# The convolution's kernel moves out of the first stage: tables of powers on GpSimd, block matmuls in the self-attention stage

**Trace summary.** How to read it: one execution, slowest core, us unless ns; L and a number is a source line. 1 busy time by engine, 2 the same in 40 slices (tenths; PEclk the granted TensorE clock), 3 DMA queues, 4 the chain that set the end, 5 groups by cost and what they waited for, 6 DMA issues and landing times.

```text
span 957.8 us, 12047 instructions
## 1 busy us (share of the span) xinstructions
PE 624.1 (65%) x3989; PEld 425.8 (44%) x3994; DVE 662.6 (69%) x1417; ACT 443.8 (46%) x746; POOL 244.1 (25%) x183
## 2 busy tenths in 40 slices
PE   5866500169999998994572238565466086748998
PEld 2355400136666665562331124222144073638997
DVE  3889956967877776763488343999996945236776
ACT  2358636615665655564031024445637230235664
POOL 3046635610000000000335200003430200007996
PEclk9878755558999999998685557877779589768999
DMA  8000393050546555333800400000000009500000
GB/s 211 2 23 3 45 123 46 4 68 7 67 60 77 69 61 69 87 99 113 257 0 0 132 0 1 0 1 0 1 1 0 0 33 427 220 0 1 2 1 12
DMA packets 33867, 55.68 MB, mean 58 GB/s; under 512 B 13417, under 2 KB 28521, under 8 KB 31601
## 3 DMA queue, kind: packets, MB, share of 16 engines
q1 hardware_dynamic: 33744, 54.91, 26.8%
q10 hardware_dynamic: 64, 0.03, 0.0%
HBM read 38.90 MB, written 1.31 MB: 42 GB/s over the span
## 4 chain that ended last, share of the span: by engine, by line
DVE 27%; PE 12%; ACT 4%; issue 4%; POOL 3%; DVEq 0%; ACTq 0%; POOLq 0%
DVE y L1642 6%; DVE EB L1684 3%; POOL prod L1254 3%; PE PS L798 2%; DVE m L1646 2%; DVE h_part L1790 2%; DVE euc L1806 2%; DVE zT L1648 2%; ACT h_part L1021 1%; DVE hw L1807 1%; PE PS L809 1%; DVE euc L1805 1%; PE PS L688 1%; PE PS L855 1%; PE PS L895 1%
## 5 line engine op out<-in xcount | busy, mean ns | idle before, releaser
L1012 ACT ACTIVATE prob<-PS 128x512 f32<-128x512 f32 x256 | 139.0, 595 | 90.5 <-PE PS L593 90.1
L1436 DVE TENSOR_REDUCE mxp<-PS 128x1 f32<-128x1024 f32 x128 | 150.7, 1219 | 27.5 <-PE PS L585 26.6
L593 PE MATMUL PS<-qst,kst 128*128 128x256 f32 x512 | 93.7, 305 | 2.6 <-ACT prob L1012 2.6
L593 PEld LDWEIGHTS PS<-qst,kst 128*128 128x128 f32 x512 | 77.2, 193 | 37.5 <-ACT prob L1012 29.6
L585 PE MATMUL PS<-kst,qst 128*128 128x512 f32 x256 | 81.4, 442 | 1.5 <-DVE mxp L1436 1.5
L574 PE MATMUL PS<-UV 128*16 128x16 f32 x512 | 16.3, 186 | 96.2 <-POOL UV L1225 60.1
L1642 DVE MAX8 y<-Asc 128x8 f32<-128x64 f32 x512 | 65.6, 208 | 15.5 <-ACT Asc L1077 15.3
L1271 POOL TENSOR_TENSOR AM<-AM,EB 128x4096 f32<-128x4096 f32 x4 | 35.5, 8864 | 150.5 <-ACT EB L1102 150.5
L610 PE MATMUL PS<-prob,vst 128*17 128x256 f32 x1024 | 69.3, 389 | 0.9 <-ACT prob L1012 0.9
L1241 POOL MEMSET wraw<- 64x512 f32 x1 | 0.5, 519 | 259.1 <-DVE zT L1499 259.1
L895 PE MATMUL PS<-z_part,gu_part 128*128 128x256 f32 x432 | 61.9, 295 | 5.7 <-POOL gu_part L1281 5.6
(11 more groups left out here) (340 smaller groups left out, 1329.6 us busy)
## 6 DMA issues: line engine op xcount, KB each, us to landing
kst<-k_hi SPq DMA_DIRECT2D x32, 256.0 KB, 6.5
gup<-in_gupT_dram SPq DMA_DIRECT2D x4, 2048.0 KB, 24.0
kst<-k_lo SPq DMA_DIRECT2D x16, 256.0 KB, 8.7
down<-in_downT_dram SPq DMA_DIRECT2D x4, 1024.0 KB, 25.9
ctxn<-in_ctx_dram SPq DMA_DIRECT2D x1, 3072.0 KB, 10.9
ctxT<-in_ctxT_dram SPq DMA_DIRECT2D x4, 512.0 KB, 5.7
opart<-ostage SPq DMA_DIRECT2D x128, 16.0 KB, 2.1
ctxT<-in_ctxT_dram SPq DMA_DIRECT2D x1, 2048.0 KB, 13.5
```

Of the source, the lines that this page charges most:

```text
L593: last = nc.tensor.matmul(bank(4 + j % 2)[:, u * T:(u + 1) * T], kst[:, h // 2 % STACKS, (2 * j + u) * P:(2 * j + u + 1) * P], qst[:, h % ...
L1012: nc.scalar.activation(prob[:, i % BUFS, :], bank(4 + i % 2), ACT.Exp, scale=HD ** -0.5)\
L1436: nc.vector.reduce_max(mxp[:, n, s:s + 1], PS[:, 2 * (s % 2):2 * (s % 2) + 2, :].rearrange("p a b -> p (a b)"), AX).then_inc(S("s_free"), 1)
```

**Timings so far.**

- median of 3 runs: 957.47 us
- the profiled execution's own time: 959.58 us
- its span: 957.8 us
- TensorE busy: 624.1 us (65%)
- VectorE busy: 662.6 us (69%)
- ScalarE busy: 443.8 us (46%)
- GpSimd busy: 244.1 us (25%)
- TensorE in window 60 to 80 us: 11.02 us of 20
- TensorE in window 140 to 160 us: 2.03 us of 20
- TensorE in window 240 to 280 us (the loop over heads): 39.14 us of 40

**Task.**

```python
# part 1: cross-attention, 16 heads of 16, over the 4096 context rows
q, k, v = x @ Wq, context @ Wk, context @ Wv          # per head
out = softmax(q k^T * hd ** -0.5) v ;  x = x + out @ Wo
# part 2: for each token, attention among its 16 heads; part 3: a quantized FFN
# part 4: cross-attention that keeps the top 32 scores of 4096 (4 heads), then FiLM,
#         and a convolution along the tokens with this kernel K:
def s4d(x, log_dt, A_re, A_im, C_re, C_im, D_skip):   # N_STATE = 64
    dt = jnp.exp(log_dt); A = A_re + 1j * A_im; C = C_re + 1j * C_im
    dtA = dt[:, None] * A
    dC = C * (jnp.exp(dtA) - 1.0) / A
    powers = jnp.exp(dtA[:, :, None] * jnp.arange(L))
    K = 2.0 * jnp.einsum('dn,dnl->dl', dC, powers).real
    n = 2 * L
    Kf = jnp.fft.rfft(K, n=n, axis=-1)
    xf = jnp.fft.rfft(x, n=n, axis=1)
    y = jnp.fft.irfft(xf * Kf.T[None], n=n, axis=1)[:, :L]
    return y + x * D_skip
# part 5: a gated scan; part 6: 32 routed experts and a shared one
```

**Patch.** K is now made from two tables, of the powers 0 to 15 of exp(dtA) (`power_v`) and of dC times the powers 0, 16, ..., 240 (`power_u`). VectorE makes the factors (`pw`) in the first stage, and GpSimd doubles the tables by complex multiplications; its program starts on them after the values are projected and the stacks that read the lower half of the keys are loaded, since the tables lie over those keys. In the self-attention stage TensorE multiplies the tables in 64 matmuls of 128 columns behind the projection of q, k and v; of each product of 128 x 128 only the blocks of matching features are used. ScalarE copies the products, and 16 DMAs pick the blocks out, in pieces of 64 bytes, and write them to memory; one DMA reads K back, TensorE turns it, and the spectrum follows. The first stage now has keys (half 0 of all chunks, then half 1), queries and values alone; the scores of the first heads (14 steps) alternate with the 16 fills of the values, and pair 0's stack is loaded when half 0 of the keys is done. The stores of finished heads count on one semaphore per parity of the head. The first search of the top scores in part 4 waits for each 512 scores instead of for all 4096. Some weights are loaded later (`load_weights(5)` behind K).

```diff
--- before
+++ after
...
+        power_u = sb("power_u", [P, 2, LA, DH], F32, tables)
+        power_v = sb("power_v", [P, 2, LA, DH], F32, tables)
...
+            sp.wait_ge(S("kv_low"), CH)
+            for par in range(2):
+                load_stack(0, par)
...
+            for par in range(2):
+                load_stack(1, par)
+            sp.wait_ge(S("pw_ready"), 1)
+            load_masks(STACKS - 1)
+            for par in range(2):
+                load_stack(2, par)
...
-            load(Kt[:, 0, :], K_scratch[0:8].rearrange("a b d -> (a b) d"), "keys2_in")
-            load(Kt[:, 1, :], K_scratch[8:16].rearrange("a b d -> (a b) d"), "keys2_in")
+            sp.wait_ge(S("Kd_kept"), 8)
+            by_entry = K_scratch.rearrange("(h m j) (a b) -> h m a j b", h=2, m=8, a=LA)
+            for half in range(2):
+                for m in range(8):
+                    load(by_entry[half, m], Kd[m:P:8, LA * half:LA * (half + 1), LA * m:LA * (m + 1)], "K_out")
+            sp.wait_ge(S("K_out"), 16 * 16)
+            load(Kn[:, :, :], K_scratch.rearrange("(t p) l -> p t l", p=P), "K_in")
+            load_weights(5)
...
+            for c in range(CH):
+                pe.wait_ge(S(f"ctxT_in{c // 2}"), 32)
+                fill_k(c, 0)
+                if c == 2:
+                    pe.wait_ge(S("wq_in"), 32)
+                    to_features(pe, z, 4, "ln0")
+                if c == 4:
+                    pe.wait_ge(S("zT_kept"), ZT["ln0"])
+                    for m in range(2):
+                        for k in range(2):
+                            last = nc.tensor.matmul(bank(5)[:, m * T:(m + 1) * T], wq[:, k, m * P:(m + 1) * P], zT[:, k, :],
+                                                    start=(k == 0), stop=(k == 1))
+                        last.then_inc(S("q_full"), 1)
+            for c in range(CH):
+                fill_k(c, 1)
...
-            for n in range(16):
-                s = n % 2
-                pe.wait_ge(S("uv_ready"), n + 2)
-                pe.wait_ge(S("K_staged"), n + 1)
-                o = bank(6 + s)[0:LA, 0:LA * LA].rearrange("a (b d) -> a d b", d=LA)
-                for d in range(LA):
-                    last = nc.tensor.matmul(o[:, d, :], UV[:, s, d, 0:LA], UV[:, s, d, LA:2 * LA],
-                                            start=True, stop=True)
-                last.then_inc(S("K_full"), 1)
-                for m in (2 * n + 4, 2 * n + 5):
-                    if m < 16:
-                        fill_v(m)
...
+            first = [(0, s) for s in range(8)] + [(1, s) for s in range(EARLY)]
+            for n in range(16):
+                if n < len(first):
+                    h, s = first[n]
                     pe.wait_ge(S("s_free"), 8 * h + s + 1)
                     scores(h, s)
-                if h == 0:
+                fill_v(n)
+                if n == 9:
                     pe.wait_ge(S("m_ready"), 1)
-                    pe.wait_ge(S("K_staged"), 17)
+                    pe.wait_ge(S("kv_high"), 2 * CH + 7)
                     max_row(0)
+            pe.wait_ge(S("kv_high"), 2 * CH + 16)
+            pe.wait_ge(S("kmask_in"), 16 * 2 * STACKS)
...
+            pe.wait_ge(S("powers"), 2)
+            for q in range(4):
+                for j in range(4 * q, 4 * q + 4):
+                    for c in range(2):
+                        for half in range(2):
+                            ns = slice(NS * half, NS * (half + 1))
+                            if q >= 2:
+                                pe.wait_ge(S("Kd_kept"), 2 * (q - 2) + half + 1)
+                            last = nc.tensor.matmul(bank(4 + 2 * (q % 2) + half)[:, j % 4 * P:(j % 4 + 1) * P],
+                                                    power_u[ns, c].rearrange("k a (m j) -> k (a m) j", j=LA)[:, :, j],
+                                                    power_v[ns, c].rearrange("k b (m j) -> k m b j", j=LA)[:, :, :, j],
+                                                    start=(c == 0), stop=(c == 1))
+                            if j % 4 == 3 and c == 1:
+                                last.then_inc(S("Kd_full"), 1)
+            pe.wait_ge(S("Kd_kept"), 8)
+            pe.wait_ge(S("keys2_in"), 16 * 4)
...
+            pe.wait_ge(S("k1_kept"), CH)
+            pe.wait_ge(S("K_in"), 16)
+            for k in range(2):
+                for t in range(TT):
+                    last = nc.tensor.transpose(bank(4)[:, k * D + t * P:k * D + (t + 1) * P], Kn[:, t, k * P:(k + 1) * P],
+                                               ident[:, :])
+            last.then_inc(S("Kf_full"), 1)
+            pe.wait_ge(S("dft_in"), 32)
+            pe.wait_ge(S("Kf_kept"), 1)
             spectrum(Kt, "Kf_full")
             pe.wait_ge(S("wints"), 1)
-            pe.wait_ge(S("k1_kept"), CH)
-            pe.wait_ge(S("Kf_kept"), 2)
+            pe.wait_ge(S("Kf_kept"), 3)
...
-            def waves(i, j, values=True):
...
-            waves(0, 0)
-            for j in range(1, 4):
-                waves(0, j)
-                stage(j - 1)
-            for j in range(4):
-                waves(1, j)
-                stage(3 + j)
-            with act.Fori(2, 4) as i:
-                for j in range(4):
-                    waves(i, j, False)
-                    stage(i * 4 + (j - 1), (j - 1) % 2)
-            stage(15)
-            act.wait_ge(S("K_out"), 17 * 16)
...
+            for q in range(4):
+                for half in range(2):
+                    g = LA * half + 4 * q
+                    copy(Kd[:, g:g + 4, :], bank(4 + 2 * (q % 2) + half), [("Kd_full", 2 * q + half + 1)], "Kd_kept")
...
+            copy(Kt[:, :, :], bank(4).rearrange("p (k d) -> p k d", k=2), [("Kf_full", 1)], "Kf_kept")
+            for n in range(2):
+                copy(Kf[:, 2 * n:2 * n + 2, :], bank(6 + n), [("Kf_full", 2)], "Kf_kept")
...
-            with pool.Fori(0, 7) as i:
-                chunks(i)
-            chunks(7, True)
...
+            def square(f):
+                re, im = pw[:, f, :], pw[:, f + 1, :]
+                a, b, c = turn[:, 0, 0, :], turn[:, 0, 1, :], turn[:, 1, 0, :]
+                link(nc.gpsimd.tensor_tensor(a, re, re, ALU.mult))
+                link(nc.gpsimd.tensor_tensor(b, im, im, ALU.mult))
+                link(nc.gpsimd.tensor_tensor(c, re, im, ALU.mult))
+                link(nc.gpsimd.tensor_tensor(re, a, b, ALU.subtract))
+                link(nc.gpsimd.tensor_tensor(im, c, c, ALU.add))
+
+            def extend(table, n, f):
+
+                known, new, part = table[:, :, 0:n, :], table[:, :, n:2 * n, :], turn[:, :, 0:n, :]
+                re, im = (pw[:, f + c, :].unsqueeze(1).unsqueeze(1).broadcast_to([P, 2, n, DH]) for c in range(2))
+                link(nc.gpsimd.tensor_tensor(new, known, re, ALU.mult))
+                link(nc.gpsimd.tensor_tensor(part, known, im, ALU.mult))
+                link(nc.gpsimd.tensor_tensor(new[:, 0], new[:, 0], part[:, 1], ALU.subtract))
+                link(nc.gpsimd.tensor_tensor(new[:, 1], new[:, 1], part[:, 0], ALU.add))
+
+            pool.wait_ge(S("pw_ready"), 1)
+            pool.wait_ge(S("fill"), 2 * CH + 16)
+            for n, loaded in enumerate((192, 96, 96)):
+                pool.wait_ge(S(f"kst_in{n}"), loaded)
+            link(nc.gpsimd.memset(power_v[:, 0, 0, :], 1.0))
+            link(nc.gpsimd.memset(power_v[:, 1, 0, :], 0.0))
+            link(nc.gpsimd.tensor_copy(power_v[:, :, 1, :], pw[:, 0:2, :]))
+            for n in (2, 4, 8):
+                square(0)
+                extend(power_v, n, 0)
+            nc.gpsimd.sem_inc(S("powers"), 1)
+            link(nc.gpsimd.tensor_copy(power_u[:, :, 0, :], pw[:, 4:6, :]))
+            for n in (1, 2, 4, 8):
+                if n > 1:
+                    square(2)
+                extend(power_u, n, 2)
+            nc.gpsimd.sem_inc(S("powers"), 1)
...
-            angles(0, 0)
-
-            with dve.Fori(0, 2) as i:
-                for j in range(4):
-                    angles(i, j + 1)
-                    products(i, j)
...
                 a, k8 = Asc[:, n % 3, :], m8[:, n % 2, :]
-                dve.wait_ge(S("A_copied"), CH * (n + 1))
                 for c in range(M // PART):
+                    if n == 0 and c % (512 // PART) == 0:
+                        dve.wait_ge(S("A_copied"), c * PART // 512 + 1)
+                    elif c == 0:
+                        dve.wait_ge(S("A_copied"), CH * (n + 1))
                     last = nc.vector.max(cand[:, 8 * c:8 * c + 8], a[:, PART * c:PART * (c + 1)])
...
```

More of the change, by code:

```diff
@@ L39 @@
 LA = 16
+DH = D // 2
 E = 32
@@ L96, in perceiver_kernel @@
         q_scratch = nc.dram_tensor("q_scratch", [2, P, 2, T], F32).ap()
-        K_scratch = nc.dram_tensor("K_scratch", [LA, LA, D], F32).ap()
+        K_scratch = nc.dram_tensor("K_scratch", [D, T], F32).ap()
         ph1 = ExitStack()
-        qst = sb("qst", [P, 4, T], F32R, ph1)
[L103 to L109, removed]
+        tables = ExitStack()
```

(111 more changed lines are left out.)

243 lines of the change are left out of this document (66 added, 177 removed).

**After the run.** Faster: a run takes 13.9% less time than it did.

The kernel after takes 824.91 us (median of 4 runs, 820.38 to 825.70) against 957.93 us before on the same chip: a ratio of 0.8608 (95% interval 0.8573 to 0.8644). The profiled execution took 820.38 us, its span is 818.5 us, against 957.8 us before.

What follows compares the result with a forecast made beforehand. The prediction took the wait for K before the loop over heads as the bound: 957.5 - 116 (loop's start) + 13 (work behind the loop) - 6 (first search) = 848.5 us; predicted 849 us, range 828 to 878.

Steps and rivals of the forecast that it cites:

- The forecast's first step, the loop's start: Before the loop over heads: its start moves from 207 us to near 91 us, removing 116 us, all on the path.
- the values were reckoned at 33 us: First stage after: values have as many multiplications as the keys, 33 us; the scores between them add some 7 us.
- the charge of 13 us for K's new place in the self-attention stage: Behind the loop: block matmuls delay second keys, exponential and turned weights; TensorE's idle time takes part; 13 us charged.
- Block matmuls of 16 to 30 us: Behind the loop: 64 matmuls of 128 columns take 16 us at the full clock, up to 30 at half.
- such idle time (some 20 us): Behind the loop: some 20 us of TensorE's idle time take part of the added work.
- The exponential on ScalarE, feared to come late: Behind the loop: the block matmuls delay the exponential on ScalarE, within the 13 us charge.
- GpSimd's tables hide: GpSimd's tables, some 80 us at 8.93 us for 2048 elements a lane, hide behind the loop of 240 us.
- the first search gives back what it was said to: First top search overlaps its scores and gives back 6 of 8.22 us.
- the forecast's way to a slower kernel: Tables slow VectorE's maxima by half through the loop and scattered store holds second stage 60 us: some 965 us; slower 0.02.

**Why the kernel is faster, and why the forecast was too high.**

**The main cause: the first stage no longer waits for K, nor stands idle for the loads of its stacks.** The loop over heads starts 123.6 us earlier (its first slot, the first step of scores and weighted values, at 217.7 us before and 94.1 us after), out of 139.3 us between the spans of the two profiled executions. Two causes make it up, each measured alone. With the making of K cut out of the kernel before, and its order left as it was, the first slot came at 139.3 us and the kernel took 886.01 instead of 955.38 us: 69.4 us (76.9 us between the spans of the profiled executions). With the kernel after in a form that projects all values before the first scores (822.66 us), made to issue its masks, stacks and queries only when all keys and values are copied, as before, the first slot went back from 94.2 to 139.7 us and the time to 868.13 us: 45.5 us. The two shifts of the first slot, 78.4 and 45.4 us, add up to the measured 123.6 us within 0.2 us; the two times add up to 114.9 us of the 133.0 us between the medians of before and after. The early loads were measured only in a kernel without K's chain. What they would bring with the chain still there was not tried, and the scores would then still stand behind its last chunk.

What K cost before was a chain through four engines for each of 16 chunks, in which TensorE waited for GpSimd's last product (60.1 us in 13 waits) and three times for ScalarE's copy of an earlier chunk, which waited itself for a store of K (36.2 us). With the stores and the waits for them left out the kernel before took 935.98 us, so 19 of the 69 us were the stores and the rest the chain. The stores ran in the queue of the stacks' loads: one store of 16 KB, issued at 114.5 us right behind six loads of 256 KB for the stacks' masks, landed 12.9 us later, where the quickest took 2.0 us, and the copy that needed its buffer waited 10.9 us. The Trainium skill, "DMA: Bandwidth & Descriptors", section "Queues, rings and completion order", says that each DMA engine consumes the descriptors of a queue in ring order; these waits agree.

**The forecast's first step, the loop's start, was right in mechanism and short in size.** It put the start at 207 us before and 91 us after and took 116 us off. Before was 217.7 us, since the first scores begin at 198.0 us and not near 188 us. After was 94.1 us, and nearly right by some luck: the values were reckoned at 33 us and took 28 us of matmuls, while the scores between them, with their waits, added some 14 us instead of 7. The term measures 123.6 us, 7.6 us more. Its telling gives K alone as what the kernel before waits for, while 45 us of the term are the early loads, which the forecast timed for the kernel after without naming them as a gain.

**The step that failed most: the charge of 13 us for K's new place in the self-attention stage.** Block matmuls of 16 to 30 us, with what they delay, were taken to lie partly on the path. The 64 block matmuls took 14 us of TensorE (337.8 to 352.0 us), at the full granted clock (1.00), and none of it shows in the time: with them, their copies and the scattering stores left out the kernel took 824.81 us, against 824.91 us with them. VectorE and GpSimd set that stage. TensorE had 19.8 us of spare time ahead of part 2's output without the block products, as it had in the kernel before (19.8 us), and 7.35 us with them. The forecast counted such idle time (some 20 us) but let it absorb only a part. The exponential on ScalarE, feared to come late, ended at 369.7 us, and VectorE first read it at 377.1 us. The stretch is 2.5 us longer in the traces, but that comes from the order in which two products begin (the last section).

**The step that was missing: the loop got shorter.** The forecast carried the loop over as it was and gave the separate semaphores of even and odd heads no term. The loop went from 226.1 to 216.4 us, a gain of 9.7 us. With both parities counted on one semaphore again the kernel after took 832.22 us, 7.3 us more, its loop 8.6 us longer from first to last Exp, and VectorE waited 13.6 us in 9 places for the stores of the head before (15.0 us before, none after). The 1.1 us left of the loop's gain is not explained.

**Right: GpSimd's tables hide, and the first search gives back what it was said to.** The tables were reckoned at 80 us, hidden behind the loop. They took 71.7 us (144.6 to 216.4 us). A multiplication of 2048 elements a lane took 4.6 us in them, instead of the 8.93 us of part 2's product that the forecast priced them by; that product began 0.06 us behind one of 3.7 us on VectorE. A loop slowed by the tables, the forecast's way to a slower kernel, did not come. Between 160 and 200 us GpSimd was busy 37.25 us, TensorE 39.96 us of 40, and the maxima took 1220 ns against 1219 ns before. These maxima read PSUM. The Trainium skill, "GPSIMD Engine Reference", section "Key points", names contention with VectorE's instructions that have two inputs in SBUF (or run in a 2-port mode); that the maxima, which are not of that kind, keep their time agrees. The first search, begun after 512 scores, ends 1.1 us behind the last of its scores instead of 8.2 us; the stretch that holds it is 7.0 us shorter, against the 6 us forecast. This rests on the two traces; no run took that edit back alone.

**Alternating scores and values brings nothing.** With all values first the kernel after took 822.66 us and its first slot began at 94.2 us. The values alone fill the wait for the first stack just as well.

In sum, the span before of 957.8 us less 123.6 us for the loop's start (forecast 116), 9.7 us for the loop (none), 1.2 us for the projection of part 2 (none), 7.0 us for the first search (6) and 0.3 us for the rest (none), with 2.5 us more in part 2 (13), is the span after of 818.5 us. The misses all point the same way and come to 30 us between the spans. The median after lies 6 us above its span, so that it is 24 us below the forecast of 849 us.

**What to carry to other kernels.**

Work that depends on weights alone and is needed late should not stand ahead of the first stage's consumers in an engine's program, even when that engine is hardly busy with it: here TensorE spent 16 us on K's matmuls, and the loop started 78 us later for them. Loads into the next stage's buffers should be issued as soon as the part that they read is ready; here that was worth 45 us once K's chain was gone. Two buffers that take turns should not share one count of their transfers, or each waits for the other's; here that cost 7 us. And an addition to a stage is to be priced against the spare time ahead of the next wait of the engine that gets it, not by a share of its length.

**What the runs showed of the hardware.**

Two products of 128 x 2048 elements, one on VectorE and one on GpSimd, both with two inputs in SBUF, took lengths that went with which of them began first. VectorE's and GpSimd's timelines in part 2, of the kernel before, second pair:

```profile
483.70 2.29 DVE L1533 TENSOR_TENSOR prod<-qkv 128x2048 f32<-128x2048 f32 x1
```

```profile
483.75 6.61 POOL L1254 TENSOR_TENSOR prod<-qkv 128x2048 f32<-128x2048 f32 x1 [2.59 <-DVEq L1537]
```

and of the kernel after, both pairs:

```profile
340.03 2.29 DVE L1461 TENSOR_TENSOR prod<-qkv 128x2048 f32<-128x2048 f32 x1 [0.15 <-DVE qkv L1450]
...
349.67 6.40 DVE L1461 TENSOR_TENSOR prod<-qkv 128x2048 f32<-128x2048 f32 x1 [0.50 <-DVE sc L1456]
```

```profile
340.07 6.71 POOL L1228 TENSOR_TENSOR prod<-qkv 128x2048 f32<-128x2048 f32 x1 [12.09 <-DVEq L1452]
349.37 4.55 POOL L1228 TENSOR_TENSOR prod<-qkv 128x2048 f32<-128x2048 f32 x1 [2.59 <-DVEq L1465]
```

Where VectorE starts first, by 0.04 to 0.05 us, it takes 2.29 us and GpSimd 6.6 to 6.7 us. Where GpSimd is 0.3 us ahead, it takes 4.55 us and VectorE's product lasts until 2.2 us after it, 6.40 us in all. So in either order the first keeps its length, and the second lasts about its own length beyond the first's end.

This is the +2.5 us of the stretch. From the first product of part 2 to the start of its last sum it is 57.0 to 57.6 us in the three traces where VectorE begins both pairs (before, before without the stores of K, after with one semaphore for the stores of heads), and 59.3 to 59.6 us in the five where GpSimd begins the second (after, after with the values first, after with late loads, after without the block products, and before without K). So the slow pair needs nothing of the change, and a kernel with the change can be without it. What puts GpSimd ahead was not tried, nor whether it differs between executions of one kernel.

The scatter of K in pieces of 64 bytes was cheap: its 16 stores, of 16 KB each, landed 1.9 us after issue (median), and SyncE needed 11.2 us to issue them all. TensorE began to turn K 15.4 us after the first store was issued, and waited 1.39 us for it, as the keys of part 4 filled the rest.
